# Turning the normalised tiles of the next batch on TensorE, and another order of the first batch's casts

**Profile.** How to read it: one execution, slowest core, us unless ns; L and a number is a source line. 1 busy time by engine, 2 the same in 40 slices (tenths; PEclk the granted TensorE clock), 3 DMA queues, 4 the chain that set the end, 5 groups by cost and what they waited for, 6 DMA issues and landing times.

```text
span 2662.6 us, 33849 instructions; the slowest of 8 cores (2656.7 to 2662.6 us)
## 1 busy us (share of the span) xinstructions
PE 2578.4 (97%) x13120; PEld 1222.7 (46%) x13120; DVE 982.0 (37%) x1464; ACT 567.2 (21%) x652; POOL 220.1 (8%) x419
## 2 busy tenths in 40 slices
PE   2999899999999999999999999999999999999999
PEld 1545344444454444444455444444445544444443
DVE  7572212462246322254235531236324633121112
ACT  5333210230042410032015231013103432101100
POOL 5003000110000200021000110012000020000000
PEclk9999999999999999999999999999999999999999
DMA  9986933674462663375464394247358149222212
GB/s 228 159 139 150 183 113 107 172 201 106 122 149 79 163 143 106 112 205 160 118 140 103 107 183 125 95 143 215 112 133 170 54 107 204 94 107 79 72 65 101
DMA packets 157690, 354.42 MB, mean 133 GB/s; under 512 B 63514, under 2 KB 63642, under 8 KB 156638
## 3 DMA queue, kind: packets, MB, share of 16 engines
q1 hardware_dynamic: 113918, 216.97, 28.1%
q0 software_dynamic: 27488, 89.15, 20.3%
q10 hardware_dynamic: 16128, 46.14, 4.4%
HBM read 347.24 MB, written 75.77 MB: 159 GB/s over the span
## 4 chain that ended last, share of the span: by engine, by line
PE 88%; DVE 6%; DMA 2%; issue 1%; ACT 1%; POOL 1%; DVEq 0%; ACTq 0%; SPq 0%; POOLq 0%
PE pw L516 44%; PE pw L527 25%; PE pw L460 4%; PE pw L697 3%; PE pw L448 3%; PE pw L501 2%; DVE idx_u L851 2%; DVE rN L852 2%; DVE max L850 1%; PE pw L452 1%; DMA oc_s<-rF 1%; PE pw L570 1%; DMA rH<-x 1%; PE pw L555 1%; DVE rH L843 1%
## 5 line engine op out<-in xcount | busy, mean ns | idle before, releaser
L516 PE MATMUL pw<-xnT,rS 128*128 128x512 bf16 x6144 | 1335.4, 379 | 13.5 <-DVE rH L843 5.9
L516 PEld LDWEIGHTS pw<-xnT,rS 128*128 128x128 bf16 x6144 | 598.9, 98 | 738.0 <-issue 22.8
L527 PE MATMUL pw<-rW,rH 128*128 128x512 bf16 x3072 | 674.1, 379 | 0.0
L843 DVE TENSOR_TENSOR rH<-pw,rH 128x1024 bf16<-128x1024 f32 x192 | 234.9, 1223 | 730.2 <-PE pw L516 666.3
L527 PEld LDWEIGHTS pw<-rW,rH 128*128 128x128 bf16 x3072 | 296.2, 98 | 361.8 <-issue 12.7
L1069 ACT ACTIVATE rH<-pw 128x1024 bf16<-128x1024 f32 x192 | 196.6, 1024 | 1231.9 <-PE pw L516 1195.3
L975 DVE SCALAR_TENSOR_TENSOR rN<-pw,rN 128x1024 f32<-128x1024 f32 x64 | 78.3, 1224 | 533.2 <-PE pw L531 533.2
L460 PE MATMUL pw<-rH,rW 128*128 128x512 bf16 x512 | 115.6, 379 | 0.0
L448 PE MATMUL pw<-rH,rW 128*128 128x342 bf16 x512 | 113.2, 308 | 0.1
L697 PE MATMUL pw<-rF 128*128 128x512 bf16 x512 | 111.2, 379 | 0.0
L1032 ACT CAST rH<-pw 128x768 bf16<-128x768 f32 x32 | 25.3, 800 | 333.2 <-DVE rN L980 275.5
(11 more groups left out here) (177 smaller groups left out, 1534.1 us busy)
## 6 DMA issues: line engine op xcount, KB each, us to landing
rS<-gu_s SPq DMA_DIRECT2D x192, 512.0 KB, 4.7
rN<-x SPq DMA_DIRECT2D x112, 512.0 KB, 4.3
out<-rN ACTq DMA_DIRECT2D x64, 512.0 KB, 2.7
rW<-Wqkv POOLq DMA_DIRECT2D x32, 768.0 KB, 26.1
rW<-wd POOLq DMA_DIRECT2D x24, 1024.0 KB, 35.0
gu_s<-gu POOLq DMA_DIRECT2D x24, 512.0 KB, 11.9
xn_s<-rN ACTq DMA_DIRECT2D x48, 256.0 KB, 2.3
rH<-x SPq DMA_DIRECT2D x16, 512.0 KB, 14.2
```

The source lines that it names most:

```text
L516: m = t.matmul(pw[u.slot][:, HALF[eta]], gw[buf][:, g, dc, :], xnT[:, dc, at:at + 512], start=(dc == 0), stop=(dc == 7))
L527: t.matmul(pw[u.slot][:, HALF[eta]], hT[:, hc, i * 128:(i + 1) * 128], wd[:, hc, HALF[eta]], start=(hc == 0), stop=False)
L843: v.tensor_mul(hT[:, hc, :], pw[u.slot][:, :], hT[:, hc, :]) \
```

**Timings so far.**

| | before |
|---|---|
| time, median of 3 | 2668.15 us (2666.73 to 2670.67) |
| profiled execution | 2664.13 us, span 2662.6 us |
| TensorE matmul busy | 2578.4 us (97%) |
| VectorE, ScalarE, GpSimd busy | 982.0, 567.2, 220.1 us |
| share of TensorE in the chain that ended last | 88% |
| q1, hardware queue: packets, share of 16 engines | 113918, 28.1% |
| granted TensorE clock, mean of the slowest core | 0.999 |

**Reference program.**

```python
xn = layernorm(x)                                  # x: (32, 2048, 1024)
q, k, v = (xn @ W + b for W, b in qkv)             # 16 heads of 64
qf, kf, vf = (rfft(t, axis=2) for t in (q, k, v))
energy = abs(qf).mean(-1)
_, idx = top_k(energy, 64)                         # of 1025 frequencies
score = (qf[idx].real * kf[idx].real).sum(-1) / sqrt(64)
out_f = broadcast(qf.mean(axis=2));  out_f[idx] = softmax(score) * vf[idx].real
attn = irfft(out_f, n=2048) @ Wo + bo
ffn = (silu(xn @ wg.T) * (xn @ wu.T)) @ wd.T       # int weights / 127, 3072 hidden
return x + attn + ffn
```

**Patch.** The DMA transposes go. In batches 1 to 3, tiles 0 to 7 are turned by TensorE straight from SBUF after chunks 3 to 10 of the second half of the batch before; tiles 8 to 15 are still stored to DRAM, loaded back untransposed, and turned after each of the eight down products. ScalarE copies each turned tile from PSUM. The cm product moves ahead of the last four Wo products, one product of gate and up in the search for the largest frequencies moves from round 7 to round 6, the transforms wait for the folds in finer steps, and in the first batch Wq, Wk, Wv are cast one per tile from tile 4 on, once twelve tiles of x have arrived, with four gate and up chunks in flight instead of two.

```diff
@@ plan_psum
         p.fill("wq", b)
         p.fill("wr", b)
+        p.fill("cm", b)
         for i in range(4, 8):
             p.fill("y", b, i)
-        p.fill("cm", b)
...
             p.fill("u", b, 1, hc)
+            if b + 1 < NB and hc in TURN_AT:
+                p.fill("t", b + 1, TURN_AT.index(hc))
         for i in range(8):
             p.fill("o", b, 1, i)
+            if b + 1 < NB:
+                p.fill("t", b + 1, 8 + i)
...
+TURN_AT = list(range(3, 11))
@@ tensor_program
-            t.wait_ge(fold_done, 2 * (b + 1))
+            t.wait_ge(fold_done, 4 * b + 3)
...
+                if dc == 0:
+                    t.wait_ge(fold_done, 4 * (b + 1))
                 u = begin("im", b, dc)
...
-            if b == 0:
-                read_out("t", b, 7)
-            else:
-                t.wait_ge(xnT_ld, 16 * ((b - 1) * 16 + 8))
+            read_out("t", b, 7)
...
-            for i in range(4, 8):
-                through_wo(i)
             t.wait_ge(inv_ld, 16 * (b + 1))
...
             m.then_inc(full[u.slot], 1)
+            for i in range(4, 8):
+                through_wo(i)
...
             for hc in range(24):
                 gate_up(b, 1, hc)
+                if b + 1 < NB and hc in TURN_AT:
+                    tile = TURN_AT.index(hc)
+                    t.wait_ge(xn_done, (b + 1) * 16 + tile + 1)
+                    transposes(b + 1, tile, xn[tile % 4])
             for i in range(8):
                 down(b, 1, i)
+                if b + 1 < NB:
+                    k = b * 8 + i
+                    t.wait_ge(xnr_ld[k % 2], 16 * (k // 2 + 1))
+                    transposes(b + 1, 8 + i, xn_re[k % 2])
@@ vector_program
-                    then(v.tensor_copy(p8[0:1, :], f[3][0:1, :]))
+                    v.tensor_copy(p8[0:1, :], f[3][0:1, :]).then_inc(fold_done, 1)
+                    v.wait_ge(fold_done, 4 * b + 1)
...
-                    then(v.tensor_sub(f[7], p8, f[7]))
+                    v.tensor_sub(f[7], p8, f[7]).then_inc(fold_done, 1)
+                    v.wait_ge(fold_done, 4 * b + 3)
                     then(v.tensor_sub(fold[6], f[3], f[6]))
                     v.tensor_add(f[3], f[3], f[6]).then_inc(fold_done, 1)
...
-                if it % 2:
-                    gate_times_up(0, 1 + it // 2)
+                if it in (1, 3, 5, 6):
+                    gate_times_up(0, 1 + (1, 3, 5, 6).index(it))
@@ scalar_program
-                        if hc - 2 in LN_AT:
+                        if hc - 2 in LN_AT and LN_AT.index(hc - 2) >= 8:
                             store_xn(b + 1, LN_AT.index(hc - 2))
-                for i in range(1, 9):
-                    store_out(b, j * 8 + i - 1)
+                        if hc in TURN_AT:
+                            xnT_out(b + 1, TURN_AT.index(hc))
+                for i in range(8):
+                    if j == 1 and b + 1 < NB:
+                        xnT_out(b + 1, 8 + i)
+                    store_out(b, j * 8 + i)
@@ sync_program
-            q.dma_start_transpose(out=xnT[:, :, t * 128:(t + 1) * 128], in_=xn_s[t]) \
-                .then_inc(xnT_ld, 16)
+        def load_xn(b, i):
+            k = b * 8 + i
+            if i >= 2:
+                filled("t", b + 1, 8 + i - 2)
+            q.dma_start(out=xn_re[k % 2], in_=xn_s[8 + i]).then_inc(xnr_ld[k % 2], 16)
...
-        q.dma_start(out=fwd, in_=c_in["fwd"]).then_inc(fwd_ld, 16)
         for t in range(12, 16):
             load_x(0, t)
+        q.dma_start(out=fwd, in_=c_in["fwd"]).then_inc(fwd_ld, 16)
...
-                if b + 1 < NB and 5 <= hc < 13:
-                    transpose_xn(b + 1, hc - 5)
@@ gpsimd_program
-            if hc >= 2:
-                g.wait_ge(gu_cast[hc % 2], 16 * (hc // 2))
-            g.dma_start(out=gu_s[hc], in_=gu_in[hc]).then_inc(gu_cast[hc % 2], 16)
+            if hc >= 4:
+                g.wait_ge(gu_cast[hc % 4], 16 * (hc // 4))
+            g.dma_start(out=gu_s[hc], in_=gu_in[hc]).then_inc(gu_cast[hc % 4], 16)
...
-            if t == 8:
+            if t == 4:
                 for i in range(12):
-                    g.wait_ge(xs_ld[i], 32 if i < 4 else 16)
-            if 8 <= t < 12:
-                cast_w(2 * t - 16)
-                cast_w(2 * t - 15)
+                    g.wait_ge(xs_ld[i], 16)
+            if 4 <= t < 12:
+                cast_w(t - 4)
```

More of the change, by code:

```diff
@@ L308, in build_program @@
     wd_cast = E(nc.semaphore("wd_cast"))
-    gu_cast = [E(nc.semaphore(f"gu{i}_cast")) for i in range(2)]
+    gu_cast = [E(nc.semaphore(f"gu{i}_cast")) for i in range(4)]
     xs_ld = [E(nc.semaphore(f"xs{i}_ld")) for i in range(12)]
@@ L339, in build_program @@
     oc_ld = [E(nc.semaphore(f"oc{i}_ld")) for i in range(2)]
-    xnT_ld = E(nc.semaphore("xnT_ld"))
+    xnr_ld = [E(nc.semaphore(f"xnr{i}_ld")) for i in range(2)]
     out_ready = E(nc.semaphore("out_ready"))
@@ L391, in build_program @@
     res = xs_next
+    xn_re = xn[0:2]
     oc_re = xn[2:4]
@@ L411, in xn_stores @@
     def xn_stores(b, t):
-        return (b - 1) * 4 + t // 4
+        return (b - 1) * 2 + t // 4 - 2
     def gw_place(b, j, hc):
@@ L708, in tensor_program @@
                 down(b, 0, i)
[L709 to L712, removed]
+            read_out("t", b, 15)
             for hc in range(24):
                 gate_up(b, 1, hc)
+                if b + 1 < NB and hc in TURN_AT:
+                    tile = TURN_AT.index(hc)
+                    t.wait_ge(xn_done, (b + 1) * 16 + tile + 1)
+                    transposes(b + 1, tile, xn[tile % 4])
             for i in range(8):
                 down(b, 1, i)
+                if b + 1 < NB:
+                    k = b * 8 + i
+                    t.wait_ge(xnr_ld[k % 2], 16 * (k // 2 + 1))
+                    transposes(b + 1, 8 + i, xn_re[k % 2])
     def vector_program(v):
@@ L997, in normalise @@
                 s.wait_ge(pair_done, (k - 4) // 2 + 1)
-            if b == 0 and t >= 4:
-                u = use["t", 0, t - 4]
+            if t >= 4 and (b == 0 or t < 12):
+                u = use["t", b, t - 4]
                 s.wait_ge(full[u.slot], u.full)
-            if b > 0 and t >= 4:
+            if b > 0 and t >= 12:
                 s.wait_ge(xn_st[t % 4], 16 * xn_stores(b, t))
@@ L1120, in scalar_program @@
                         m.then_inc(free[u.slot], 1)
-            u = filled("cm", b)
-            s.copy(cm_t, pw[u.slot][0:16, :]).then_inc(free[u.slot], 1)
+                    u = filled("cm", b)
+                    s.copy(cm_t, pw[u.slot][0:16, :]).then_inc(free[u.slot], 1)
             for r in (0, 2, 4, 6):
@@ L1161, in load_gw @@
             if b == 0 and j == 0:
-                q.wait_ge(gu_cast[hc % 2], 16 * (hc // 2 + 1))
+                q.wait_ge(gu_cast[hc % 4], 16 * (hc // 4 + 1))
             q.dma_start(out=gw_flat[buf], in_=gu_s[hc]).then_inc(gw_ld[buf], 16)
@@ L1199, in sync_program @@
                 q.dma_start(out=xf_s[:, D:XROW], in_=c_mark).then_inc(mark_st, 16)
-                q.wait_ge(fold_done, 2)
+                q.wait_ge(fold_done, 4)
                 filled("t", 0, 15)
@@ L1264, in sync_program @@
                         for i in range(4):
-                            q.wait_ge(xn_st[i], 16 * 4 * (b + 1))
+                            q.wait_ge(xn_st[i], 16 * 2 * (b + 1))
                         q.wait_ge(xn_done, 16 * (b + 2))
+                        for i in range(2):
+                            load_xn(b, i)
                     else:
@@ L1273, in sync_program @@
                 q.dma_start(out=fwd, in_=c_in["fwd"]).then_inc(fwd_ld, 16)
-            for i in range(8):
-                if i >= 2:
-                    load_down(b, 8 + i)
+            for i in range(2, 8):
+                load_down(b, 8 + i)
                 if b + 1 < NB:
-                    transpose_xn(b + 1, 8 + i)
+                    load_xn(b, i)
     def gpsimd_program(g):
```

**Effect.** Change in run time: +1.1%.

The changed kernel takes 2698.33 us where the kernel before took 2668.15 us; the ratio is 1.011 (1.0087 to 1.0133), so it is some 23 to 35 us slower. Some executions are disturbed, with a lower clock on one die; all times here are of undisturbed ("fast") executions. The profiled spans are 2696.8 us after and 2662.6 us before, 34.2 us apart.

What follows compares the result with a forecast made beforehand. The prediction took TensorE, busy for 97% of the span, to set the pace. It summed 2668.15 + 21.6 - 3 - 4 - 3.5 = 2679 us, rounded, with a range of 2667 to 2688 us.

Steps and rivals of the forecast that it cites:

- casting four gate and up chunks at a time instead of two: First batch's gate and up casts: claimed to remove no wait that TensorE's list shows; no term in the sum.
- The turning costs 21.6 us: Batches 1 to 3: 48 tiles transposed on TensorE at 0.45 us each add 21.6 us; the removed DMA transposes save nothing.
- ScalarE's 48 evictions: ScalarE's extra copies of transposed tiles from PSUM: claimed to fit beside chunks of 7 us, with no new wait expected.
- 3 us from moving one product ahead in the search: Search for the largest frequencies: one product a round earlier saves 3 us of TensorE's 5.9 us wait, in four times.
- 4 us from the cm product ahead of four Wo products: At the last four Wo products: the cm product placed first fills waits of 4.3 and 1.8 us, counted as 4 us.
- 3.5 us at the start, from the finer waits for the folds and the smaller doses of weight casts: First batch: transform products no longer held by the last two fold operations, weight casts in smaller doses; together 3.5 us saved.

**Why the prediction was wrong.**

The prediction was 2679 us with a range up to 2688: slower, but by 11 us where it was 30. The direction and the largest term held; a wait that was not in the sum at all brought the rest.

**The main cause.** The slowdown has two parts of nearly the same size. Turning the tiles on TensorE costs 6.7 us in each of three batches, 20.1 us by the starts of the same work in the two traces: put alone on the kernel before, it gave a ratio of 1.0070 (1.0045 to 1.0094). And in the first batch TensorE stands for 19.5 us before its first gate and up chunk, because SyncE's loads were held up behind a store of many short rows caught among the casts; with the slower clock right after, this is 21 us. Of these 41 us some 6 us come back in the search and at the cm product; the profiled spans are 34.2 us apart.

**The step that failed: casting four gate and up chunks at a time instead of two was booked as zero, since it "removes no wait".** It removes none, and together with two other edits it makes the largest new one. I looked at the casts for what they would free and not for what else uses the DMA engines at that time, and the sum has no term for the move of fwd, the table of the forward transform, in SyncE's queue. SyncE's queue holds a store of 1025 rows of 256 bytes. Before, it was through by 42 us, as the casts began. In the change fwd moved behind the last tiles of x and the weight casts came earlier, so the store was still in the queue when the casts began; four in flight leave hardly a pause (between 90 and 160 us they took 96.9% of the engines' time, two in flight 78.6%), and in that stretch SyncE's queue got 195 packets through against 455 of the casts. SyncE's next issue, the load of the table inv, took 94.39 us instead of 0.36, and the chunks were loaded at 164 us instead of 92 us. The Trainium skill's page "DMA: Bandwidth & Descriptors", section "Queues, rings and completion order", says that each DMA engine takes turns between the queues that have work, a packet at a time; the trace agrees in kind, since some short packets got through all along among the long ones, and 617 passed in 5 us as the first 18 chunks were done; it does not show the turns on a single engine, and 195 to 455 is not one to one. That SyncE's issue was held because its queue was full is my inference; no row names what it waited for.

Neither part does it alone. With two casts in flight and all the rest of the change kept, the wait for the chunk is gone and the kernel took 2680.1 and 2680.3 us. With four in flight but fwd and the weight casts where they were before, the waits for chunks are 4.9 us and the ratio to the kernel before is 1.0062 (1.0039 to 1.0085). With the store issued by ScalarE at the start and all else as in the change, SyncE's issue took 0.35 us, the wait was 3.1 us and the kernel took 2687.5 and 2690.4 us; there the start was 3.1 us later. So the 21 us need the store caught in SyncE's queue and casts that hardly pause; four in flight have a smaller cost of their own, some 5 us. With fwd in its new place and only the weight casts put back late, the wait was still 18.6 us: the place of fwd is enough to let the store be caught. It is a close race: on one core of that execution the casts began 2 us later, the store got through, and the core's span was 14 to 21 us shorter than those of the other seven.

**The turning costs 21.6 us, since the DMA transposes were off the path: right.** It measured 20.1 us by the starts of the same work, eight tiles between chunks taking 3.57 us, which is the 0.45 us per tile read from an existing transpose in the stream. ScalarE's 48 evictions brought no wait of their own in TensorE's list, as forecast.

**3 us from moving one product ahead in the search: right in kind, sized too low.** The small transposes after it (eight in the trace; the prediction says 16) start 1.29, 1.30, 0.94 and 1.30 us earlier against the work ahead of them in the four batches, 4.8 us together. TensorE's wait of 5.9 us for VectorE in the search went, and 1.1 us came back at the small transposes, on the same VectorE queue.

**4 us from the cm product ahead of four Wo products: sized too high.** It gave about 0.4 us per batch, 1.5 us. ScalarE still has to empty the same products before TensorE can go on: the waits of 4.3 us at the Wo products and 1.8 us at the cm product turned into 2.1 and 1.7 us at the Wo products (1.7 for ScalarE's copy of cm) and 1.8 us at the products behind them.

**3.5 us at the start, from the finer waits for the folds and the smaller doses of weight casts: none in the change.** As a mean of the eight cores the first transform product started at 68.19 us before and at 68.42 us after. GpSimd, which also computes the reciprocal deviations of the normalisation, stood 7.58 us waiting for twelve tiles of x before its first cast. With the weight casts alone put back late it started at 67.27 us, with all casts and fwd as before at 67.24 us: the finer waits give some 0.9 us, of which 0.6 us can be chance, and the earlier weight casts took it away.

**What to carry to other kernels.**

When a change puts more bulk transfers in flight, list what else is queued on the DMA engines in that stretch, above all transfers of many short rows: here a short store that got through in some 10 us ahead of the casts held its queue for over 90 us among them. Look at the issue times of the queue that feeds the critical engine, not only at that engine's waits, and get small-row transfers through before the bulk starts. And ask of every edit, also of a load that only changes its place in a queue, what now stands before or behind it. The DMA transposes that nobody waited for cost TensorE nothing that a run shows; on TensorE, 97% busy, each tile cost its full 0.45 us.

**What the hardware showed that I had not expected.**

One issue instruction on SyncE itself lasted 94.39 us. And the long wait cost more than its length: TensorE's granted clock was 0.50, the lower level (1.2 GHz), while it stood idle, and it was still short of full speed in the first chunk. The windows of the kernel after, with busy time of each engine, then the granted clock, the DMA share and GB/s:

```profile
155.00:172.00 17.00, 0.00 (x0) 0.00 (x0) 1.12 (x6) 1.95 (x2) 0.00 (x0) 0.50 0.68 141
172.00:181.00 9.00, 8.64 (x37) 3.58 (x41) 0.06 (x1) 2.31 (x2) 0.00 (x0) 0.82 0.99 375
181.00:200.00 19.00, 18.90 (x106) 8.68 (x103) 16.26 (x22) 3.78 (x6) 0.00 (x0) 1.00 0.24 86
```

The first chunk took 8.52 us there, and 7.08 us before, at a granted clock of 1.00.
